# Attention values of eight heads in one run of matmuls, with 16 buffers for the exponentials

**Trace summary.** The page is one execution under the profiler, slowest core; times in us unless marked ns, Lnnn a source line. Parts: engine busy times, 40 slices in busy tenths (PEclk is TensorE's granted clock), DMA queues, the critical chain, the costliest instruction groups (busy, mean ns, idle before and its releaser), DMA issues.

```text
span 2184.4 us, 50685 instructions
## 1 busy us (share of the span) xinstructions
PE 2070.1 (95%) x17484; PEld 1853.8 (85%) x17484; DVE 1635.9 (75%) x3337; ACT 1284.3 (59%) x2168; POOL 954.0 (44%) x916
## 2 busy tenths in 40 slices
PE   4799999999999998499999999999999999999998
PEld 3577777777776776399999999999999999999998
DVE  6688888888888886377777777777777777777775
ACT  1356566656556555266666666666666666666664
POOL 4134333333333342255555544455555545445552
PEclk9799999999999999699999999999999999999999
DMA  2457665666655563112411411413214133132110
GB/s 75 125 134 129 134 132 130 128 128 134 133 129 134 122 134 118 73 30 32 139 29 33 144 29 25 140 29 93 81 31 143 31 83 85 29 82 82 29 21 3
DMA packets 151103, 192.11 MB, mean 88 GB/s; under 512 B 35528, under 2 KB 132558, under 8 KB 149008
## 3 DMA queue, kind: packets, MB, share of 16 engines
q1 hardware_dynamic: 107296, 110.23, 22.5%
q0 software_dynamic: 43760, 81.27, 14.9%
HBM read 306.40 MB, written 60.85 MB: 168 GB/s over the span
## 4 chain that ended last, share of the span: by engine, by line
PE 86%; DVE 5%; ACT 3%; issue 3%; DMA 1%; SPq 1%; POOL 1%; DVEq 0%; ACTq 0%; POOLq 0%
PE bank L1406 21%; PE bank L1408 21%; PE bank L1407 21%; PE bank L1474 5%; PE bank L1413 5%; PE bank L1462 3%; PE bank L1445 3%; DVE mx L1017 2%; PE bank L1401 2%; PE bank L1585 1%; PE bank L1511 1%; ACT probs L770 1%; PE bank L1484 1%; DVE xT_lo L1001 1%; DMA kst<-parts_rows 1%
## 5 line engine op out<-in xcount | busy, mean ns | idle before, releaser
L1406 PE MATMUL bank<-xeT_hi,w_lo 128*128 128x256 f32 x2272 | 644.0, 283 | 6.4 <-DVE hid L1272 4.9
L1408 PE MATMUL bank<-xeT_hi,w_hi 128*128 128x256 f32 x2272 | 643.5, 283 | 0.0
L1407 PE MATMUL bank<-xeT_lo,w_hi 128*128 128x256 f32 x2272 | 643.0, 283 | 0.0
L1257 DVE TENSOR_TENSOR w_lo<-w_raw,w_hi 128x1024 fp32r<-128x1024 f32 x426 | 514.1, 1221 | 161.9 <-ACT w_hi L822 152.1
L822 ACT ACTIVATE w_hi<-w_raw 128x1024 fp32r<-128x1024 f32 x426 | 439.9, 1050 | 9.3 <-DMA w_raw<-in_L_ffn_W,weight_now 9.3
L1406 PEld LDWEIGHTS bank<-xeT_hi,w_lo 128*128 128x128 f32 x2272 | 433.8, 191 | 7.0 <-DVE hid L1272 5.1
L1407 PEld LDWEIGHTS bank<-xeT_lo,w_hi 128*128 128x128 f32 x2272 | 433.7, 191 | 0.0
L1408 PEld LDWEIGHTS bank<-xeT_hi,w_hi 128*128 128x128 f32 x2272 | 433.6, 191 | 0.0
L770 ACT ACTIVATE probs<-bank 128x512 f32<-128x512 f32 x512 | 297.3, 605 | 217.5 <-PE bank L1462 217.3
L1017 DVE TENSOR_REDUCE mx<-bank 128x2 f32<-128x512 f32 x512 | 342.9, 688 | 64.8 <-PE bank L1445 51.6
L1406 PE MATMUL bank<-w_hi,hid_lo 128*128 128x256 f32 x1136 | 326.9, 288 | 0.0
(11 more groups left out here) (187 smaller groups left out, 3528.3 us busy)
## 6 DMA issues: line engine op xcount, KB each, us to landing
kst<-parts_rows SPq DMA_DIRECT2D x384, 64.0 KB, 2.7
parts_rows<-qparts SPq DMA_DIRECT2D x32, 384.0 KB, 3.3
parts_rows<-kparts SPq DMA_DIRECT2D x32, 384.0 KB, 2.7
qst<-parts_rows SPq DMA_DIRECT2D x64, 192.0 KB, 3.0
x_tok<-in_x SPq DMA_DIRECT2D x32, 256.0 KB, 5.6
out_x<-x_tok SPq DMA_DIRECT2D x32, 256.0 KB, 6.5
qst<-parts_rows SPq DMA_DIRECT2D x64, 128.0 KB, 3.2
y_rows<-y_tok SPq DMA_DIRECT2D x32, 256.0 KB, 2.2
```

Of the source, the lines that this page charges most:

```text
L1257: dve.tensor_tensor(piece(w_lo[b], n), piece(w_raw[b], n), piece(w_hi[b], n), ALU.subtract)\
L1406: pe.matmul(dst, st_lo, mv_hi, start=start, stop=False)
L1407: pe.matmul(dst, st_hi, mv_lo, start=False, stop=False)
L1408: return pe.matmul(dst, st_hi, mv_hi, start=False, stop=stop)
```

**Old kernel.**

- time, median of 3 runs: 2186.35 us (2185.01 to 2187.11)
- the profiled execution: 2186.27 us, span 2184.4 us
- mean granted TensorE clock: 0.981
- busy over the span: PE 95%, PEld 85%, DVE 75%, ACT 59%, POOL 44%
- chain that ended last: PE 86%, DVE 5%, ACT 3%, issue 3%
- values (L1474) on that chain: 5%

**Task.**

```python
x = x * s1[:, None, :]
x = (x - mu) * rsqrt(var + 1e-5)
q, k = heads((x @ q_weight.T) * q_dc), heads((x @ k_weight.T) * k_dc)
v_flat = (x @ v_weight.T) * v_dc * s2
attn = softmax(einsum('bhqd,bhkd->bhqk', q, k) * d ** -0.5)
out = einsum('bhqk,bhkd->bhqd', attn, heads(v_flat))       # the values
y = (out @ w_weight.T) * w_dc + (v_flat @ u_weight.T) * u_dc
top_v, top_i = top_k(clip(y @ Wr, -1e4, 1e4), 2)           # the choice of experts
ye = (silu(xe @ W1) * (xe @ W3)) @ W2                      # xe: tokens of an expert, up to its capacity
result = x_in + sum_of_two(weight * ye of the token's experts)
```

**Change tried.** The values of heads 0 to 7 are made in one go in place 14 of the slot, and those of heads 8 to 15 in place 1 of the next slot. For that each of the 16 heads has a buffer of its own for its exponentials, which wait at heads 0 and 8 for the values of the element before. The eviction of the first two groups moves from place 18 to place 16. The 16 KB a partition come from the low part of the first expert's weights: its tile now lies in memory that the attention gives back, so its six splits on DVE come behind the last slot and the plan of the steps.

```diff
-        w_lo0 = sb("w_lo0", [P, 3, C * F], F32R)
...
-        probs = [sb_attention(f"probs{n}", [P, C, S]) for n in range(8)]
+        probs = [sb_attention(f"probs{n}", [P, C, S]) for n in range(H)]
...
-        w_lo = [w_lo0, sb("w_lo1", [P, 3, C * F], F32R)]
+        w_lo = [sb("w_lo0", [P, 3, C * F], F32R), sb("w_lo1", [P, 3, C * F], F32R)]
...
             def exps(t, p, h):
-                if h in (8, 12):
-                    act.wait_ge(av_done, (t * 4 + (h // 4 - 1)).value)
+                if h % 8 == 0 and not (t.i is None and t.first == 0):
+                    act.wait_ge(av_done, (t * 4 + (h // 4 - 2)).value)
                 act.wait_ge(t_filled, (t * H + (h + 1)).value)
-                act.activation(probs[h % 8][:, :, :], st_ps[h % 2][:, :].rearrange("p (c q) -> p c q", c=C),
+                act.activation(probs[h][:, :, :], st_ps[h % 2][:, :].rearrange("p (c q) -> p c q", c=C),
                                ACT.Exp).then_inc(p_ready, 1)
...
-                    if i == 18 and has(s, 0):
+                    if i == 16 and has(s, 0):
                         ev_o(s, p, 0)
...
-                for n in range(PIECES):
-                    if s.i is None and s.first == B - 2 + n // 2:
-                        split_low(Count(0), 0, n)
...
             def last():
                 plan()
+                for n in range(PIECES):
+                    split_low(Count(0), 0, n)
                 take_low(Count(0), 0)
...
-                                        vaug[p][:, c, h, :], probs[h % 8][:, c, :], start=(c == 0), stop=(c == C - 1),
+                                        vaug[p][:, c, h, :], probs[h][:, c, :], start=(c == 0), stop=(c == C - 1),
...
                     if i == 1 and has(s, -1):
+                        values(s - 1, 1 - p, 2)
                         values(s - 1, 1 - p, 3)
-                    if i in (9, 13, 17) and has(s, 0):
-                        values(s, p, (i - 9) // 4)
+                    if i == 14 and has(s, 0):
+                        values(s, p, 0)
+                        values(s, p, 1)
```

**Outcome.** Run time went up by 0.78%.

The changed kernel takes 2203.85 us (median of 6 runs, 2199.85 to 2205.55) against 2186.36 us for the kernel before: slower, ratio 1.0078, 95% interval 1.0065 to 1.0091.

A forecast was written before the change was run, and what follows sets the result against it. TensorE was taken to bound the attention phase, with 86% of the chain of waits. Per slot 1.24 + 0.25 - 0.40 - 0.38 - 0.1 = 0.6 us gained, 18 us over 30 slots: 2168 us, range 2150 to 2184 us.

The forecast's parts named there:

- The border of a run: TensorE weight loads idle 0.21 us before and 0.41 us after each values run; two fewer borders save at most 1.24 us a slot.
- The wait ahead of the logits: Between the product with w and the logits, the moved run no longer covers making yT on DVE: 0.40 us lost.
- The wait ahead of the counts: At the slot's end, the third group's run no longer covers the choice of experts: 0.38 us lost.
- the exponential: The slot's last run of values no longer waits for an exponential, as the third group runs then: 0.25 us gained.
- The eviction ahead of two exponentials: The eviction, now standing before two exponentials in the slot, may cost 0.1 us.
- The handover: After the last slot, DVE's six late splits, 7.1 us, fit into its 9.32 us of idle time.
- The way to the other side: Waits refill the borders' gain, third group delays eviction and logits chain 0.34 us a slot: 2196 us; slower, chance 0.11.
- the first side: Whole kernel faster by over 0.2%, chance 0.74, from 0.6 us gained a slot over 30 slots.

**Why the prediction was wrong.**

**The main cause.** The kernel became slower by 17.5 us (2203.85 against 2186.36 us) because runs of values left places where they filled waits for VectorE, and one of them went to a place where it costs its time. At the end of the stretch from the product with w to the routing counts, TensorE waits for a chain on VectorE that takes 1.32 us in both kernels. With the third group's run taken out of that stretch and put at the opening of the next slot, and the first two groups left where they were, the stretch took 12.41 us against 12.47 us with the run in it, while the opening grew from 3.81 to 4.37 us: 0.50 us a slot. With the first two groups joined behind the logits and the third left in its place, the stretch took 12.71 us: 0.24 us more. The changed kernel's slot is 25.99 us against 25.30 us, and over 28 slots the traces differ by 19.65 us; the rest of the program gives back a little.

**Place, not length.** With the same groups in the same stretches of the slot, but as four short runs, the kernel took 2218.19 us, 1.0138 of the time before (1.0121 to 1.0155). With the 16 buffers and the late splits alone it took 2191.6 us, 1.0013 (1.0003 to 1.0022). So moving the runs costs about 27 us and joining them gives back about 14 us of it (2218.19 - 2203.85). To the buffers and the splits 3 us are left; in their trace TensorE also waited for keys from DRAM, which it did not in the trace of the changed kernel.

**The border of a run, 0.62 us forecast, 0.22 to 0.23 us measured.** The forecast added the idle time of the weight loads, 0.21 us ahead of a run and 0.41 us behind it, as if TensorE stood still. It doesn't: loads run ahead of the matmuls, and in the 0.41 us behind a lone run the array works off what was loaded. In the joined run the loads take 1.45 us in place of 2 x 0.59 us, and the same 0.41 us follow. Two short runs take 2 x 1.00 us to the next piece's start and a long one 1.87 us, which saves 0.13 us; with the 0.1 us by which the first matmul of a run starts later than usual (0.31 us behind the start of the pair ahead of it, where pairs stand 0.22 us apart) that is 0.23 us a merger. With four short runs, the stretch to the counts and the opening are 0.20 and 0.24 us longer than with two long ones, 0.22 us a merger. So 1.24 us a slot was to be had by the forecast, and about 0.45 us were there. The Trainium skill, "TensorEngine Tiling (Array Packing)", section "Key Properties", says that a change of tiling mode drains TensorE. The trace agrees in that a border exists, and measures it at about 0.22 us.

**The wait ahead of the logits, 0.40 us forecast, 0.33 us measured.** With the first group's run gone from ahead of them, the logits wait for the making of yT on VectorE, 7.7 us in 23 slots, at most 0.4 us in one. This step held.

**The wait ahead of the counts, 0.38 us forecast, 0.85 us measured.** The forecast took the choice of experts as what the counts wait for. They also need their PSUM bank, and the piece that had it before is read by VectorE 0.40 us longer; the trace before showed that read too, ending at 785.65 us where the forecast took 785.25 us. With the counts in the other bank the wait was 0.37 us, almost the forecast's figure; the time fell only from 2203.85 to 2200.18 us. The opening, 0.20 us longer, took back a part of the 0.48 us, and in some slots TensorE waited for keys from DRAM.

**The two terms that failed, and the sum with them put right.** The forecast summed 1.24 us for two borders and 0.25 us for the exponential, less 0.40, 0.38 and 0.1 us: 0.6 us a slot to the good. The borders were almost three times too large, and the wait ahead of the counts was less than half its size. Read from the start of one piece to the start of the next, on the mean of the slots from 200 to 700 us, the logits come 0.72 us and the counts 1.23 us behind the pair of scores ahead of them, where pairs stand 0.22 us apart: 0.50 and 1.01 us lost. With 0.45 us for the borders and 0.3 us for the exponential the sum is 0.45 + 0.3 - 0.50 - 1.01 = -0.76 us a slot, near the -0.69 us measured.

**The same by place: what a run is worth where it stands.** The forecast said that the matmuls stay the same in number, so that only borders and bared waits change the sum. It priced the bared waits as a run's end against the next result on VectorE, each by itself. The stretch of the third group, from the transposed maxima to the counts, went from 431.71 - 430.18 = 1.53 to 414.42 - 412.97 = 1.45 us: 0.08 us for a run of 1.00 us that left. The stretch of the first group, from the product with w to the logits, went from 423.01 - 419.20 = 3.81 to 405.00 - 401.76 = 3.24 us: 0.57 us for such a run. At the opening the joined run takes 1.86 us in place of 1.01 us, and of those 0.85 us only 0.32 us come back by the exponential that is no longer waited for (434.51 - 433.43 = 1.08 us before, 416.89 - 416.13 = 0.76 us after). That last term, 0.25 us forecast, was about right.

**One wait turns into another.** With the logits behind one more pair of scores and the counts behind a projection, both waits were gone and the kernel took 2222.99 us, 1.0158 (1.0141 to 1.0175): scores waited 0.89 and 0.79 us for maxima and 0.56 us for an exponential in their stead. Scores are no cover for VectorE, since they wait for it; values are, where their operands have been made. The first and the third group's runs in the kernel before were such cover: no wait stands ahead of them.

**The eviction ahead of two exponentials, 0.1 us forecast.** It was not tried by itself. With the third group put back to its old place the eviction stayed early, and there the stretch to the counts took 12.71 us against 12.47 us, which the wait ahead of the logits alone could explain. With the first two groups back, which kept it too, the stretch took 12.41 us, so no cost of it shows. It stays open.

**The handover, no loss forecast, 1.1 us measured.** The six splits do fit into VectorE's idle time, as forecast. But while they run, GpSimd's first fetch of tokens takes 3.17 us in place of 1.06 us. It ends 0.93 us behind the last split, and so does the same fetch, of 2.55 us, with the buffers and the late splits alone. The last slots of the changed kernel more than make up for it: from the end of the steady slots to the first work of the experts it is 1.2 us quicker. The Trainium skill, "SBUF — State Buffer", section "SBUF: two separate sides", says that GpSimd, which writes the descriptors of its own DMAs, can be locked out of an SBUF port pair that it shares with VectorE. The traces agree as far as the one fetch that coincides with the splits goes, and the next, behind the splits, took 1.00 us.

**The way to the other side that the forecast named** was the right one: the border's gain refilled by waits, and the third group left to delay the opening. It was priced at 0.34 us a slot and 2196 us; 0.69 us a slot were measured. The price took the run at the 0.59 us of its weight loads, where it holds TensorE for 1.00 us. It was given a chance of 0.11 while the gain on the first side was overstated almost threefold.

**What to carry to other kernels.**

When a piece of work is moved, price it at both ends: how much shorter the stretch it leaves becomes, and how much longer the stretch it enters. Where an in-order engine goes at the pace of others, a piece whose operands are ready is cover and costs little; anything put in its place must not hang on the same engines, or the wait only moves. And read a border between runs from the start of one piece to the start of the next on the matmuls, not from gaps in the weight loads.

**What the runs showed of the hardware that was not expected.**

Sixteen matmul records of the values, with a 128 x 32 stationary operand, add 1.87 - 1.00 = 0.87 us when they are joined to a run, 54 ns each. Eight records with a 128 x 128 operand and as many columns take 1.73 us on the chain of waits, 216 ns each. So four column groups together take the time of one full operand: the factor of four is there in full. The weight loads of a lone run are quicker than that (0.59 us for 16) and those of the second half of a joined run are not (1.45 - 0.59 = 0.86 us), so in these rows the loads run ahead at first and then go at the pace of the matmuls. At the end of a run, lone or joined, they are ahead by the same 0.41 us.
